# One load order, a repacked dt stage and a fused spectrum product in a 16-image network kernel

### What does this kernel compute?

```
proj = einsum('kcd,bkdl->bkcl', x_proj_w, xs)        # 6 + 16 + 16 rows
dts, Bs, Cs = split(proj, [6, 16, 16])
dt = softplus(einsum('kdr,bkrl->bkdl', dt_proj_w, dts) + dt_proj_b)
u  = dt * xs                                         # feeds the scan, with Bs, Cs

h  = relu(bn(einsum('bnc,hc->bnh', layernorm(x), w1)))   # n: the 3136 positions
X  = fft(h, axis=1, norm='ortho')
xr = relu(X.real * rd - X.imag * idg + rb)               # rd, idg: diagonals
xi = relu(X.imag * rd + X.real * idg + ib)
y  = ifft(xr + 1j * xi, axis=1, norm='ortho').real
x  = x + bn(einsum('bnh,ch->bnc', y, w2))
```

### Which lines change?

Three stages are edited, and the scan reads C from the tensor that now holds B and C together.

- Forward stage: `loads_two_ahead` in place of `loads_and_stores`; three loads go out first, and then the load of image b+3 ahead of the store of image b.
- dt stage: the bias of dt enters through row 38 of the projection's weights, set to one in `raw` by a bias operand. |x| is one operation on all three rows of PSUM and max(x, 0) is fused into the last sum, which reads PSUM. The "+1" moves to ScalarE, the correction's subtraction from GpSimd to VectorE. Stores take two chunks at a time. B and C are stored once as float32; B is loaded back once per image, packed on all 128 partitions, split and stored. GpSimd has no work. Rings of 4 for `pos` and `ln` are gone; `ln` has 2 places.
- Spectrum stage: t1 + t2 on GpSimd and t1 - t2 on VectorE, after four products to t2, become eight fused operations of VectorE that read PSUM and t1.

```diff
+def loads_two_ahead(sp, B, load, store):
+    for b in range(3):
+        load(b, b % 2)
+    def turn(i, more):
+        load(2 * i + 3, 1)
+        store(2 * i, 0)
+        if more:
+            load(2 * i + 4, 0)
+        store(2 * i + 1, 1)
+    if B > 4:
+        with sp.Fori(0, B // 2 - 2) as i:
+            turn(i, True)
+    turn(B // 2 - 2, False)
     for s in range(2):
         store(B - 2 + s, s)
...
 # forward_phase, SyncE
-            loads_and_stores(sp, B, load, store)
+            loads_two_ahead(sp, B, load, store)
...
 # dt_phase, SyncE: stores of a pair of chunks, where completes(m)
-                    for d in range(2):
-                        sp.dma_start(c_dram[b, d, kk, :, t], raw[64 * d + NS:64 * d + 2 * NS, r]).then_inc(c_stored[r], 16)
-                    sp.wait_ge(lo_ready, after(q))
-                    for d in range(2):
-                        dst = b_dram[b, d].rearrange("(f kk n) l -> n f kk l", f=3, kk=2)[:, :, kk, t]
-                        sp.dma_start(dst, bc[64 * d:64 * d + NS, r]).then_inc(b_stored[r], 16)
...
-            loads_one_ahead(sp, B, load, store)
+                for d in range(2):
+                    sp.dma_start(bc_dram[b, d, m // NCH, :, t], raw[64 * d:64 * d + 2 * NS, r, part]).then_inc(raw_stored[r], 16)
...
+            pipeline(sp, B, [(0, load), (9, store_raw), (13, store), (28, store_pieces)], M)
...
 # dt_phase, TensorE
-                pe.wait_ge(pos_ready, room(q, 2))
+                pe.wait_ge(dt_ready, room(q, 2))
...
 # dt_phase, ScalarE
-                act.activation(raw[:, r], psX[:, m % 2, 0:CH], ACT.Copy).then_inc(raw_ready, 1)
+                act.activation(raw[:, r, half], psX[:, m % 2, 0:CH], ACT.Identity, bias=one_row[:]).then_inc(raw_ready, 1)
...
-                for t in range(3):
-                    a = act.activation(e[:, m % 2, t], psT[:, m % 2, t, 0:CH], ACT.Abs, bias=bias(t))
-                a.then_inc(abs_ready, 1)
-                act.wait_ge(dt_ready, room(q, R))
-                for t in range(3):
-                    a = act.activation(pos[:, place(s, m, R), t], psT[:, m % 2, t, 0:CH], ACT.Relu, bias=bias(t))
+                act.activation(e[:, m % 2], psT[:, m % 2, :, 0:CH], ACT.Abs).then_inc(abs_ready, 1)
...
+                act.activation(w1[:, m % 2], e[:, m % 2], ACT.Identity, bias=one[:]).then_inc(w1_ready, 1)
...
-            pipeline(act, B, [(0, project), (1, parts), (0, high), (2, log)], M)
+            pipeline(act, B, [(2, log), (1, magnitude), (0, project), (1, exponential), (16, load_packed), (18, high), (20, middle), (1, plus_one)], M)
...
 # dt_phase, VectorE
-                v.tensor_tensor(dt[:, r], ln[:, r], pos[:, r], ALU.add).then_inc(dt_ready, 1)
+                v.scalar_tensor_tensor(dt[:, r, :, half], psT[:, m % 2, :, 0:CH], 0.0, ln[:, m % 2], ALU.max, ALU.add).then_inc(dt_ready, 1)
...
-            pipeline(v, B, [(0, split), (1, plus_one), (0, middle), (3, softplus), (1, rounding), (3, times_x)], M)
+            pipeline(v, B, [(2, rounding), (3, lambda b, s, i, m: times_x(b, s, i, m, True)), (2, log1p),
+                            (19, rest), (21, low), (3, lambda b, s, i, m: times_x(b, s, i, m, False)), (2, softplus)], M)
-        @block.gpsimd
...
-            pipeline(pool, B, [(2, log1p), (0, low)], M)
...
 # spectrum_phase, TensorE
-                pe.wait_ge(t2_ready, room(q, 2))
+                pe.wait_ge(diff_ready, room(q, 2))
...
 # spectrum_phase, GpSimd and VectorE
-                pool.tensor_tensor(both[:, m % 2, 0:nk], t1[:, m % 2, 0:nk], t2[:, m % 2, 0:nk], ALU.add).then_inc(sum_ready, 1)
...
-                for r in range(2):
-                    for j in range(NB):
-                        xi = psX[:, m % 2, j:2 * nk:2, H:2 * H]
-                        o = v.tensor_scalar(t2[:, m % 2, 0:nk, j, r], xi, dg[:, 1 - r, j:j + 1], None, ALU.mult)
-                o.then_inc(t2_ready, 1)
-                v.wait_ge(t2_ready, after(q))
                 v.wait_ge(g_ready, room(q, 2))
-                v.tensor_tensor(diff[:, m % 2, 0:nk], t1[:, m % 2, 0:nk], t2[:, m % 2, 0:nk], ALU.subtract).then_inc(diff_ready, 1)
+                for weights, out, ready in ((dg, both, sum_ready), (minus, diff, diff_ready)):
+                    for r in range(2):
+                        for j in range(NB):
+                            xi = psX[:, m % 2, j:2 * nk:2, H:2 * H]
+                            o = v.scalar_tensor_tensor(out[:, m % 2, 0:nk, j, r], xi, weights[:, 1 - r, j:j + 1], t1[:, m % 2, 0:nk, j, r], ALU.mult, ALU.add)
+                    o.then_inc(ready, 1)
```

More of the change, by code:

```diff
@@ L248, in loads_and_stores @@
                 store(2 * i + s, s)
+    for s in range(2):
+        store(B - 2 + s, s)
+def loads_two_ahead(sp, B, load, store):
[11 more added lines that the diff above has]
+    turn(B // 2 - 2, False)
     for s in range(2):
@@ L876, in order, with dt_phase @@
     return x[:, 8 * c:8 * c + 8] if k == 0 else x[:, :, 8 * c:8 * c + 8].rearrange("p h w -> p w h")
-def dt_phase(nc, B, xc_dram, w, dt_dram, u_dram, b_dram, c_dram, a_dram):
+def dt_phase(nc, B, xc_dram, w, dt_dram, u_dram, b_dram, bc_dram, a_dram):
     M = 2 * NCH
-    R = 4
+    PAIR = 2 * CH
+    RR, DR, UR = 4, 4, 2
+    HALF = L // 2
     with Phase(nc, "dt") as p:
@@ L888, in dt_phase @@
         wdt = p.sb("wdt", [128, 2, 3, 128])
-        bdt = p.sb("bdt", [128, 6])
+        one_row = p.sb("one_row", [128, 1])
+        one = p.sb("one", [128, 1])
         al = p.sb("a_log", [128, 6, NS])
[L891 to L894, removed]
+        raw = p.sb("raw", [128, RR, PAIR])
+        e = p.sb("e_then_lost", [128, 2, 3, CH])
         w1 = p.sb("w1", [128, 2, 3, CH])
[L896 to L900, removed]
+        ln = p.sb("ln", [128, 2, 3, CH])
+        dt = p.sb("dt", [128, DR, 3, PAIR])
+        u = p.sb("u", [128, UR, 3, PAIR])
+        packed = p.sb("b_packed", [128, HALF])
+        pieces = p.sb("b_pieces", [128, 3, HALF], BF16)
         psX = p.ps("psX", [128, 2, 512])
@@ L921, in dt_phase, with place, stores_before, completes @@
         u_ready = p.sem("u_ready")
[L922 to L932, removed]
+        packed_loaded = p.sem("packed_loaded")
+        hi_ready = p.sem("hi_ready")
+        rest_ready = p.sem("rest_ready")
+        mid_ready = p.sem("mid_ready")
+        lo_ready = p.sem("lo_ready")
+        raw_stored = [p.sem(f"raw_stored{r}") for r in range(RR)]
+        b_stored = p.sem("b_stored")
+        dt_stored = [p.sem(f"dt_stored{r}") for r in range(DR)]
+        u_stored = [p.sem(f"u_stored{r}") for r in range(UR)]
+        def place(m, ring):
+            c = m % NCH
+            return c // 2 % ring, slice(c % 2 * CH, c % 2 * CH + CH)
+        def stores_before(b, m, ring):
+            kk, c = divmod(m, NCH)
+            return 4 // ring * (2 * b + kk) + c // 2 // ring
+        def completes(m):
+            c = m % NCH
+            return c % 2 == 1 or c == NCH - 1
+        def span(m):
+            c = m % NCH
+            lo = c // 2 * PAIR
+            return slice(lo, (c + 1) * CH), slice(0, (c + 1) * CH - lo)
         block = p.block()
@@ L938, in _ @@
             sp.dma_start(wdt[:], w["dt_projT"]).then_inc(const, 16)
-            sp.dma_start(bdt[:], w["dt_proj_b"]).then_inc(const, 16)
+            sp.dma_start(one_row[:], w["one_row"]).then_inc(const, 16)
             sp.dma_start(al[:], w["A_log"].rearrange("j d p n -> p (j d) n")).then_inc(const, 16)
-            for r in range(R):
-                sp.sem_inc(b_stored[r], 32)
-                sp.sem_inc(c_stored[r], 32)
+            for r in range(RR):
+                sp.sem_inc(raw_stored[r], 32)
+            for r in range(DR):
                 sp.sem_inc(dt_stored[r], 48)
-            for r in range(2):
+            for r in range(UR):
                 sp.sem_inc(u_stored[r], 48)
+            sp.sem_inc(b_stored, 96)
             sp.wait_ge(a_done, 2)
@@ L949, in _, with load @@
             sp.wait_ge(const, 80)
-            def load(b, s):
+            def load(b, s, i, m):
+                if m > 0:
+                    return
                 sp.wait_ge(x_psum, room(b * M + M - 1, 2 * M))
@@ L977, in _, with store_raw @@
-            loads_one_ahead(sp, B, load, store)
[L978 to L983, removed]
+            def store_raw(b, s, i, m):
+                if not completes(m):
+                    return
+                r, (t, part) = place(m, RR)[0], span(m)
+                sp.wait_ge(raw_ready, after(b * M + m))
+                for d in range(2):
+                    sp.dma_start(bc_dram[b, d, m // NCH, :, t], raw[64 * d:64 * d + 2 * NS, r, part]).then_inc(raw_stored[r], 16)
@@ new lines, in store @@
+            def store(b, s, i, m):
+                if not completes(m):
+                    return
+                kk, (t, part) = m // NCH, span(m)
+                for ready, buf, r, dram, done in ((dt_ready, dt, place(m, DR)[0], dt_dram, dt_stored), (u_ready, u, place(m, UR)[0], u_dram, u_stored)):
```

(129 more changed lines are left out.)

77 lines of the change are left out of this document (24 added, 53 removed).

### What does the profiler show before the change?

How to read it: one execution, slowest core, us unless ns; L and a number is a source line. 1 busy time by engine, 2 the same in 40 slices (tenths; PEclk the granted TensorE clock), 3 DMA queues, 4 the chain that set the end, 5 groups by cost and what they waited for, 6 DMA issues and landing times. The chain is left out here.

```text
span 29092.3 us, 294366 instructions
## 1 busy us (share of the span) xinstructions
PE 21390.3 (74%) x72027; PEld 10831.9 (37%) x72027; DVE 23430.2 (81%) x21722; ACT 12870.6 (44%) x17367; POOL 17329.9 (60%) x9508
## 2 busy tenths in 40 slices
PE   6888897444577777777777777777777098778778
PEld 2333343111233333333333333333333033574575
DVE  7778503887899999999999999999999452576486
ACT  2222413555444444444444444444444065346346
POOL 1222002444699999999999999999999030033033
PEclk9999998777899999999999999999999599878878
DMA  1000544444788888888888888888888962325335
GB/s 38 14 14 14 110 107 114 137 137 136 176 198 200 196 198 199 196 197 199 196 197 199 197 197 199 196 198 200 198 196 194 227 172 72 91 65 86 93 67 85
DMA packets 2335760, 4295.22 MB, mean 148 GB/s; under 512 B 900535, under 2 KB 1347800, under 8 KB 2288763
## 3 DMA queue, kind: packets, MB, share of 16 engines
q1 hardware_dynamic: 2301530, 4149.25, 63.7%
q10 hardware_dynamic: 33024, 134.89, 1.4%
HBM read 3494.71 MB, written 788.91 MB: 147 GB/s over the span
## 5 line engine op out<-in xcount | busy, mean ns | idle before, releaser
L1454 POOL TENSOR_TENSOR scan_c_then_hc<-scan_h,scan_c_then_hc 128x784 f32<-128x784 f32 x6144 | 11216.6, 1850 | 622.3 <-DVE scan_h L1423 615.7
L1311 PE MATMUL scan_psY<-scan_c_then_hc,scan_ident 128*128 128x512 f32 (+1 forms) x24576 | 9001.9, 499 | 11.0 <-ACT scan_y L1368 9.6
L1423 DVE TENSOR_TENSOR_SCAN scan_h<-scan_da,scan_h,scan_psB 128x784 f32<-128x784 f32 x3456 | 6241.1, 1834 | 0.0
L1358 ACT ACTIVATE scan_da<-scan_dt,scan_at 128x784 f32<-128x784 f32 x4608 | 4352.0, 944 | 3847.2 <-DVE scan_h L1423 3847.2
L1311 PEld LDWEIGHTS scan_psY<-scan_c_then_hc,scan_ident 128*128 128x128 f32 x24576 | 4401.9, 193 | 3724.2 <-issue 3046.6
L1298 PE MATMUL scan_psB<-scan_brow,scan_sel 96*128 96x512 bf16 (+1 forms) x12288 | 2899.6, 338 | 3786.4 <-DVE scan_h L1423 3566.4
L1404 DVE TENSOR_TENSOR scan_psB<-scan_u,scan_psB 128x784 f32<-128x784 f32 x4608 | 4296.7, 962 | 296.8 <-PE scan_psB L1298 246.8
L1446 POOL TENSOR_TENSOR scan_b_then_db<-scan_u,scan_b_then_db 128x784 f32<-128x784 f32 x1536 | 2845.1, 1852 | 445.6 <-ACT scan_b_then_db L1346 445.2
L1298 PEld LDWEIGHTS scan_psB<-scan_brow,scan_sel 96*128 96x128 bf16 x12288 | 845.4, 98 | 5812.7 <-DVE scan_h L1423 5320.4
L2102 POOL TENSOR_TENSOR spectrum_both<-spectrum_t 96x896 f32<-96x896 f32 (+2 forms) x256 | 674.9, 2636 | 3272.3 <-DVE spectrum_t L2120 3272.3
L1346 ACT ACTIVATE scan_b_then_db<-scan_psB 128x784 f32<-128x784 f32 x1536 | 1266.2, 824 | 2732.7 <-PE scan_psB L1298 2456.8
(11 more groups left out here) (245 smaller groups left out, 28525.8 us busy)
## 6 DMA issues: line engine op xcount, KB each, us to landing
scan_c_then_hc<-c_rows SPq DMA_DIRECT2D x3072, 784.0 KB, 9.1
scan_dt<-dt SPq DMA_DIRECT2D x384, 392.0 KB
scan_u<-u SPq DMA_DIRECT2D x384, 392.0 KB
dt<-dt_dt SPq DMA_DIRECT2D x224, 448.0 KB, 2.7
u<-dt_u SPq DMA_DIRECT2D x224, 448.0 KB, 2.7
spectrum_y<-first_step SPq DMA_DIRECT2D x64, 1218.0 KB
y<-scan_y ACTq DMA_DIRECT2D x192, 392.0 KB, 8.6
scan_brow<-b_rows SPq DMA_DIRECT2D x384, 147.0 KB
```

The lines of the kernel that those rows point to most:

```text
L1311: mm = pe.matmul(psY[:, lo:hi], ident[:], hc[:, i % CR, lo:hi], start=n == 0 and d == 0, stop=n == NS - 1)
L1358: act.activation(out, dt[d][:, t0:t0 + SC], ACT.Exp, bias=0.0, scale=at[d][:, n:n + 1]).then_inc(da_ready, 1)
L1423: dve.tensor_tensor_scan(h[:, n, way], decay[:, way], db[:, way], 0.0 if c == 0 else h[:, n, last:last + 1], ALU.mult, ALU.add).then_inc(h ...
L1454: pool.tensor_tensor(c, h[:, n], c, ALU.mult).then_inc(hc_ready, 1)
```

### How fast was the old version?

| | before |
|---|---|
| median of three runs | 29082.47 us |
| profiled execution, time / span | 29094.04 us / 29092.3 us |
| busy over the span: PE, VectorE (DVE), ScalarE (ACT), GpSimd (POOL) | 74%, 81%, 44%, 60% |
| mean granted TensorE clock, share of full | 0.909 |
| dt stage, 4800 to 7600 us: DVE, ACT, POOL, PE busy | 2268.73, 1447.14, 1385.30, 1306.77 us |
| dt stage: granted clock, DMA share, rate | 0.71, 0.49, 137 GB/s |
| first and last copy to raw; last multiply to u | 4771.1 and 7561.9 us; 7602.0 us |
| forward stages, 24650 to 24900 us: PE, DVE busy of 250 us | 194.97, 116.51 us |
| spectrum stages, 25400 to 25650 us: PE, DVE, POOL busy of 250 us | 190.22, 202.05, 97.38 us |
| spectrum, subtraction to diff (L2124) and copy out (L2144), mean | 1087 ns, 544 ns |

### What did the forecast say?

The dt stage was taken as bound by VectorE and stores at 8.0 us per chunk, spectrum by VectorE, forward by PE's wait for x; 29082 - 990 - 200 - 230 = 27660 us, range 27350 to 27960.

### Faster or slower?

The kernel now needs 5.1% less time.

The kernel after takes 27619.96 us (median of four runs, 27608.38 to 27630.62) against 29088.68 us for the kernel before beside it (29074.43 to 29112.68): a ratio of 0.9494, 95% interval 0.9478 to 0.9511. Some 1470 us are gone.

What follows compares the result with a forecast made beforehand.

Steps and rivals of the forecast that it cites:

- a ring closed over VectorE: Old dt stage: ScalarE's copy to raw waits for a C store queued behind waits for u; 12.6 us per chunk.
- VectorE's new work: Changed dt stage: three multiplies at 0.8 us and 0.25 us for the split's share, 4.7 + 2.4 + 0.25 = 7.3 us per chunk.
- the dt term: dt stage: 224 chunks at 8.0 us plus 60, 1850 us instead of 2840, saving 990 us.
- the 60 us added for the start of the stage: dt stage: the 60 in the forecast sum 224 x 8.0 + 60 = 1850 us.
- The margin of 0.7 us over VectorE's work: dt stage: 8.0 us per chunk taken over VectorE's 7.3, since stores need some 220 GB/s where the stage moved 137.
- the rival: psT to dt: depth-2 rings leave no overlap, 15.2 us per chunk, stage 3400 us, kernel about 29210; chance of slower 0.02.
- The forward stages were to give 200 us: Forward stages: PE waits 244 us for the load of x; with the load going out earlier, 200 us should go.
- The spectrum stages were to give 230 us: Spectrum stages: VectorE's group falls from 6.4 to 5.3 us without GpSimd; 0.9 us of 256 groups saved, 230 us.
- ScalarE's turn and TensorE's own work: Spectrum stages: said to hold back part of VectorE's gain per group, leaving 0.9 us.
- GpSimd beside it stretched one operation: Spectrum stages: one VectorE operation takes 2.42 us, its twin of equal size 0.61 us, with GpSimd adding beside it.

### Why was the prediction right in its total, and where its terms missed?

The main cause of the gain lies in the dt stage, 856 of the 1468 us by which the span fell. The old stage spent, per chunk of 12.7 us, 10.2 us on VectorE work stretched by GpSimd beside it, and the rest on a turn through one in-order queue, in which a store of C stood behind a wait for u. In the old kernel, moving the stores of C and B ahead alone gave 28622 us, taking GpSimd's two subtractions to VectorE alone gave 28614 us, and both together, without the change's packing, fusing and pairing, 28306 us; their dt stage took 2029 us, where the old one took 2831 and the changed one 1975. So taking away these two causes is worth 802 of the 856 us. Alone they are worth 467 and 480 us, so they overlap by 145 us; the old kernel's timeline has a place where the store of u, with a store of C behind it, waits for three multiplies stretched to 5.59 us.

Per chunk of 448 columns, in the dt stage between 5000 and 6500 us (1500 us over the chunks in it):

| kernel | chunk, us | VectorE busy, us |
|---|---|---|
| before | 12.7 | 10.2 |
| before, stores of C and B ahead | 10.5 | 9.7 |
| before, GpSimd's work on VectorE | 10.6 | 8.8 |
| before, both | 9.0 | 8.7 |
| after | 8.8 | 6.9 |
| after, one subtraction back on GpSimd | 9.1 | 7.4 |
| after, VectorE's chain ahead of its multiplies | 8.1 | 7.0 |

The total was forecast as 27660 us and measured as 27620 us, and the range held it. Term by term:

- That the old dt stage was a ring closed over VectorE, through a queue and with operations slowed by GpSimd, was right: the edits of the old kernel show it. The forecast price of VectorE's new work, 7.3 us per chunk, was close too (6.9 busy).
- The size of the dt term was wrong: 990 us forecast, 856 measured, because the chunk takes 8.8 us and not 8.0 (the 60 us added for the start of the stage, which were not needed, took some of that back). The margin of 0.7 us over VectorE's work had been given to the stores' rate. The stores of u do cost some, 115 us in the stretch or 0.7 us per chunk, but the larger idle time of VectorE is 217 us, 1.3 us per chunk, and comes from the ring of two PSUM places: sum to dt, product on TensorE, three operations on ScalarE, correction, subtraction, sum again. That ring was named only as the rival, at 15.2 us per chunk with no overlap; it does not need to be that bad to cost something. With the three multiplies moved behind it, and nothing else changed, the kernel took 27473 us instead of 27620, that wait fell from 217 to 18 us, and the stage moved 229 GB/s instead of 211, so the rate was not what held it.
- The forward stages were to give 200 us and gave 320. The mechanism was right: before, TensorE waited 122 us for x in each, and with the earlier loads it does not wait. The step that missed was to take less than the wait. All of it went, and the matmuls that were left got shorter: the four groups of matmuls of the first forward stage summed to 554.8 us before and to 518.6 us after, with the granted clock at 0.88 in one and 1.00 in the other. 122 + 36 = 158 us, against 160.6 measured. The 200 us should have been 244 plus the matmuls at the faster level. The Trainium skill, page "TensorE: Matmul & The Clock Gate", Part 1, says that the clock follows how busy TensorE has been; the two stages agree. No run made this edit alone; but it is the only one in these stages, which stand between barriers, so the point rests on the two traces.
- The spectrum stages were to give 230 us and gave 311, 1.2 us per group of frequencies where 0.9 was taken. The forecast's own prices gave 1.1 us (6.4 less 5.3), cut to 0.9 for ScalarE's turn and TensorE's own work. VectorE's busy time per group fell by 1.3 us (567.30 us over 104 groups before, 447.34 over 108 after), and nearly all of it came through, so the price was too low and the cut too deep. That GpSimd beside it stretched one operation was right: it cost 2.42 us, and 0.60 us without GpSimd. But in the old kernel, with the unfused sum done by VectorE and nothing else changed, the two stages took only 95 us less (the kernel 28970 us). The other 216 us go with the fused operations by difference, and no run shows them by themselves. TensorE's products to Z also shortened, from 323 to 290 ns, at a granted clock of 0.86 instead of 0.75.
- The errors of the terms are -134, +120 and +81 us, and the unchanged stages lost 19 us; together that leaves 48 us. The waits and the stretched operations were read rightly; that the total came so close is luck: two terms too small made up for one too large.

### What carries over to other kernels?

Give an engine's work to GpSimd only after looking at what VectorE's operations cost beside it: here two subtractions moved to VectorE made it busy for less time, not more. In a queue that waits in order, put the store that the front of the pipeline needs ahead of those that wait for its end. And when a stage's busiest engine has been relieved, look for the next ring before pricing the stage by busy time: the order of steps within it, here three multiplies between a correction and a sum, can be worth as much as the operations saved.

### What did the runs show of the hardware?

- VectorE is blocked by whole operations of GpSimd and does not share a rate with it: a cast of 448 columns took 0.38 us alone and 3.21 us beside a GpSimd operation of 3.11 us that had started 0.15 us earlier; with one GpSimd operation per chunk only the multiplies beside it stretched, from 0.81 to 1.81 us. The Trainium skill, page "SBUF — State Buffer", section "Who interferes with whom", says that the one that comes second blocks fully until the first has ended, and these two durations agree.
- The subtraction of 1344 columns took 3.65 us on GpSimd, with VectorE at work beside it (602.46 us over 165 of them), and 1.55 us on VectorE.
- A wait that ends can be worth more than its length, since the matmuls of the same stage ran at a higher granted clock without it (1.00 instead of 0.88 in the first forward stage): 36 us on top of 122.
